# The key stacks of the second attention move from SyncE's DMA queue to GpSimd's

## The chip, the cores and the metric

One Trainium2 chip, all eight cores, one program on each. Two cores share a sequence of 512 tokens; each computes everything up to the second attention for the whole sequence and from there on the queries of its own half. There is no communication between cores. The metric is the device time in microseconds of the slowest core.

## What is computed

A macaron block in float32 on x of 4 x 512 x 512, with 32 heads of 16 dimensions; the change lies in the second attention:

```python
x = x + 0.5 * _L0_ffn_ref(_layernorm(x), ...)      # routed low-rank
x = x + _L0_attn_ref(_layernorm(x), ...)           # one key/value head, alibi, causal
x = x + 0.5 * _L0_ffn_ref(_layernorm(x), ...)
x = x + 0.5 * _L1_ffn_ref(_layernorm(x), ...)      # dense + mixed low-rank experts
x = x + _L1_attn_ref(_layernorm(x), ...)           # 32 key heads, alibi, causal, biases
x = x + 0.5 * _L1_ffn_ref(_layernorm(x), ...)
```

and there, per head, `softmax(q k^T / 4 + alibi + causal) v`, with the maximum of each row subtracted ahead of the exponential.

## The kernel before

The program is written engine by engine: five instruction streams with semaphores between them, each in the order of its code. Names that end in 0 belong to the first attention, those with 1 to the second (tag `h_`).

Projections of the second attention come in four chunks of 128 columns (8 heads), keys and queries in turn: K0, Q0, K1, Q1, K2, Q2, K3, Q3 (`HEAD1`). TensorE projects a chunk, ScalarE copies the high part of each number into `k_parts1` or `q_parts1` (line 755), VectorE the rest, the low part (line 949), and GpSimd stores both parts to DRAM, to `spread_k` (512 KB) and `spread_q1` (256 KB), in `store_parts` (line 352). Both stores of a chunk raise `spread_out[c % 2]`. The parts buffers hold two chunks, so ScalarE's copies of chunks 2 and 3 wait for the stores of chunks 0 and 1.

The scores are worked in eight units of four heads. A unit needs a stack: `Qs1_i` and `Ks1_i`, three of each, in which the rows are high and low parts of the 16 dimensions one under the other, with two rows of slopes or positions at the top and two of maxima at the bottom, so that one matmul over 128 rows gives an exact score with its alibi term and its maximum. `load_stack` (line 1200) fills stack n % 3: three DMAs for the queries (128, 8 and 64 KB), two for the keys (16 rows, 128 KB, and 32 rows, 256 KB), and adds 16 to `loaded[n % 3]` for each. It waits for both stores of the chunk, and from stack 3 on until the scores of unit n - 3 are done (`s_ready`).

TensorE computes each score tile twice: first with 126 rows for the maximum (line 517; masks on 519), which VectorE reduces (`maxima`, line 963) and splits (`split_max`, lines 973 and 975), TensorE turns (line 529), ScalarE copies (line 764), and SyncE sends by DMA into the stack's last two rows (`load_max`, line 1214); then with 128 rows (line 547, masks 549) for the exponentials (line 772) and the product with the values (line 562). The maxima of unit n + 2 are begun inside unit n, and there the first matmul waits for stack n + 2 (`stack_loaded`).

SyncE's stream in the second attention, per unit n: the maxima of n + 1; for n of 1 to 4 two blocks of the output weights, 256 KB each (`w_o1`, line 1253, which lie in the place of `w_v1` and bear its name in the profile); for even n from 2 the store of the inverse sums (line 1232), which waits for VectorE's reciprocal, and this for the sums of `pack`; `load_stack` of n + 3; for even n the load of the inverses; then `pack` (lines 1225 and 1227), which takes the sums and outputs of unit n apart. One DMA queue takes its transfers in the order of issue. GpSimd has nothing in its stream there but the eight stores of `store_parts`; from chunk 2 on the K store first waits until stack c - 1 is loaded.

Of the kernel before, what the change touches and what calls it, by code (L numbers as in the profile page):

```python
# [22 lines left out]
F32 = mybir.dt.float32  # L23
# [16 lines left out]
HEADS, HD = 32, 16  # L40
# [9 lines left out]
UH = 4  # L50
UNITS = HEADS // UH
CH = P // HD
CHUNKS = HEADS // CH
STACKS = 3
PART0 = 2
# [36 lines left out]
class Attention:  # L92
# [32 lines left out]
ATT1 = Attention(  # L125
    "h_", True, OWN,
    [(0, (0, 1)), (0, (2, 3))] + [(1, (j,)) for j in range(UH)], 4,
    [(kt, (0, 1, 2, 3)) for kt in range(QT)],
    (2, 2, 4, 4), (1, 2, 3, 4), 7)


def macaron(nc, w, out):
# [8 lines left out]
    def sem(name):  # L141
        return ctx.enter_context(nc.semaphore(name))

    def sems(tag, names):
        return {n: sem(tag + n) for n in names.split()}
# [4 lines left out]
    def dram(name, shape):  # L150
        return nc.dram_tensor(name, shape, F32, kind="Internal").ap()

    with ctx:
# [41 lines left out]
        def pair(name, shape):  # L195
# [31 lines left out]
        w_base, Qs1, Ks1, w_q1 = then[0:2], then[3:6], then[6:9], then[9:11]  # L227
# [24 lines left out]
        spread_k = dram("spread_k", (CHUNKS, 2 * HD, CH, SEQ))  # L252
# [14 lines left out]
        zeroed1, keys1_in, ones_in, own_in, stored = (  # L267
            sem(n) for n in ("zeroed1", "keys1_in", "ones_in", "own_in", "stored"))
# [11 lines left out]
        AT = {}  # L280
        for at in (ATT0, ATT1):
            s = sems(at.tag, "proj hi_done lo_done ready bank_read s_split max_split rows_out max_in s_ready exp_done pv_done o_done "
                             "gathered inverted inv_out inv_in norm_done s_norm out_done x_done " + ("s_bias" if at.own_k else "kv_in v_in v_ready v_read"))
            s["spread_out"] = [sem(f"{at.tag}spread_out{i}") for i in range(2)]
            s["loaded"] = [sem(f"{at.tag}loaded{i}") for i in range(STACKS)]
            s["packed"] = [sem(f"{at.tag}packed{i}") for i in range(2)]
            AT[at.tag] = s

# [27 lines left out]
        def chunk_parts(at, kind, c):  # L316
            parts = q_parts0 if not at.own_k else q_parts1 if kind == "Q" else k_parts1
            return parts[:, 2 * (c % 2):2 * (c % 2) + 2, :]
# [23 lines left out]
                eng.wait_ge(s["bank_read"], at.max_at[item] + 1)  # L342

        def stack_loaded(eng, at, n):
            loads = 5 if at.own_k else 3
            eng.wait_ge(AT[at.tag]["loaded"][n % STACKS], (n // STACKS + 1) * loads * 16)

        def store_parts(eng, at, i, kind, c):

            eng.wait_ge(AT[at.tag]["lo_done"], i + 1)  # L350
            dst = spread_q[at.tag][c, 2:, :, :] if kind == "Q" else spread_k[c]
            eng.dma_start(dst.rearrange("(i d) h t -> (d h) i t", i=2), chunk_parts(at, kind, c).bitcast(F32)  # L352
                          ).then_inc(AT[at.tag]["spread_out"][c % 2], 16)
# [7 lines left out]
        with nc.Block() as block:  # L361
            @block.tensor
            def _(pe):
# [139 lines left out]
                def max_scores(at, n, lo, hi):  # L503

                    s = AT[at.tag]
                    for g in range(lo, hi):
                        if g == 0:
                            stack_loaded(pe, at, n)
                        item = ("A", n, g)
                        if at.at[item] >= 3:  # L510
                            item_read(pe, at, at.items[at.at[item] - 3])
                        qt, heads = at.groups[g]
                        wide, mask = at.keys(g), causal_own if at.own_k else causal
                        masked = SHARERS * P if at.own_k else P
                        view = turning[at.at[item] % 3][:, 0:len(heads) * wide].rearrange("p (h k) -> p h k", k=wide)
                        for i, j in enumerate(heads):
                            pe.matmul(view[:, i, :], queries(at, n)[0:MAX0, j, tile_of(qt)],  # L517
                                      keys(at, n, j, MAX0, slice(0, wide)), start=i == 0, stop=False)
                        pe.matmul(view[:, :, wide - masked:wide], identb[:],  # L519
                                  mask[:].unsqueeze(1).broadcast_to([P, len(heads), masked]),  # L520
                                  start=False, stop=True).then_inc(s["ready"], 1)
# [597 lines left out]
            def _(pool):  # L1119
# [9 lines left out]
                def split_half(i):  # L1129
# [17 lines left out]
                    if name not in places:  # L1147
                        for p in range(2):
                            pool.dma_start(cut_dram[name][p, :, :, cols], cut[p][:].bitcast(F32)).then_inc(cut_stored, 16)

                pool.memset(ident[:], 0.0).then_inc(zeroed, 1)
                pool.memset(identb[:], 0.0).then_inc(zeroed, 1)
                pool.iota(part_i[:], [[0, 1]], base=0, channel_multiplier=1).then_inc(iotas, 1)
# [28 lines left out]
                    pool.memset(vv1[:, t, :, :, 1], 1.0).then_inc(ones_in, 1)  # L1182
                for i, (kind, c) in enumerate(HEAD1):
                    if kind == "K" and c >= 2:
                        pool.wait_ge(AT["h_"]["loaded"][c - 1], 5 * 16)
                    store_parts(pool, ATT1, i, kind, c)

            @block.sync
            def _(sp):
# [3 lines left out]
                def load_stack(at, n):  # L1193
                    s, c, h = AT[at.tag], n // 2, (n % 2) * UH
                    sp.wait_ge(s["spread_out"][c % 2], (2 if at.own_k else 1) * (c // 2 + 1) * 16)
                    if n >= STACKS:
                        sp.wait_ge(s["s_ready"], (n - STACKS + 1) * len(at.pieces))

                    def load(stack, src, row, lo, hi):
                        sp.dma_start(stack[n % STACKS][row:row + hi - lo, :, :].bitcast(F32),  # L1200
                                     src[c, lo:hi, h:h + UH, :]).then_inc(s["loaded"][n % STACKS], 16)

                    Q = Qs1 if at.own_k else Qs0
                    load(Q, spread_q[at.tag], 2, 2, 2 + 2 * HD)
                    load(Q, spread_q[at.tag], 0, 0, 2)
                    load(Q, spread_q[at.tag], 2 + 2 * HD, 2, 2 + HD)
                    if at.own_k:
                        load(Ks1, spread_k, PART0, 0, HD)
                        load(Ks1, spread_k, PART0 + HD, 0, 2 * HD)

                def load_max(at, n):
                    s = AT[at.tag]
                    sp.wait_ge(s["rows_out"], n + 1)
                    sp.dma_start(queries(at, n)[MAX0:P, :, :].bitcast(F32), nm_rows[:, 0:at.queries].bitcast(F32)
                                 ).then_inc(s["max_in"], 16)
# [77 lines left out]
                s = AT["m_"]  # L1293
# [108 lines left out]
```

## Time and profile before

| | |
|---|---|
| median of three runs | 387.33 us (384.87 to 388.95) |
| the profiled execution | 386.67 us |
| span of its slowest core (core 5) | 384.9 us |
| spans of the eight cores | 374.2 to 384.9 us |
| TensorE busy on core 5 | 322.9 us (84%) |
| VectorE, ScalarE, GpSimd busy | 209.1, 110.5, 79.2 us |
| second attention, first stack load to last unit's scores, core 5 | 259.58 to 344.52 us |
| chain that ended last, DMA's share of the span | 16%, of it `Ks<-spread_k` 5% and `Qs<-nm_rows` 5% |
| DMA queues | SyncE 23.33 MB, GpSimd 12.58 MB |

A span is from the first to the last instruction of a core, and the profiled time lies 1.8 us above the longest. Rows of the profile name the tiles without their numbers: `Ks<-spread_k` is a load of a key stack, `Qs<-nm_rows` that of the maxima. The clock in the views is TensorE's granted clock, 1.00 being 2.4 GHz and 0.50 being 1.2 GHz.

### The profile page before, as it was taken

The page shows a single profiled execution, that of the slowest core. Times are in us where ns is not written, and L with a number is a line of the kernel's source. Part 1 is how long each engine was busy: PE and PEld are TensorE (multiplying, and loading weights), DVE is VectorE, ACT ScalarE, POOL GpSimd, SP SyncE. Part 2 cuts the span into 40 slices and gives each one's busy share as a digit, 9 for nine tenths or more (in the row PEclk, how much of TensorE's full clock was granted, in tenths as well). Part 3 has the DMA queues.
Part 4 walks back from the last instruction along what each step waited for, and adds up shares of the span by engine and source line. Part 5 has one row for each costly group of instructions (what it writes and reads, how often), then busy time and mean ns, then how long its engine had stood idle before and what let it go on. Part 6 is the DMA issues. An engine that isn't in the chain of part 4 may idle for free.

```text
span 384.9 us, 5350 instructions; the slowest of 8 cores (374.2 to 384.9 us)
## 1 busy us (share of the span) xinstructions
PE 322.9 (84%) x2008; PEld 214.1 (56%) x2008; DVE 209.1 (54%) x579; ACT 110.5 (29%) x187; POOL 79.2 (21%) x76
## 2 busy tenths in 40 slices
PE   1797837699989999898589999996689697989596
PEld 1657735344555555445456867895456364655274
DVE  5996419365757577108988265222635373531832
ACT  1340402235544554610121102231024132342010
POOL 7003845455754000000900000030300000000000
PEclk9998978599999999999899969999989897799759
DMA  7960296735744130100500011028905847300001
GB/s 179 217 182 2 61 296 171 266 111 169 225 133 111 32 72 16 32 0 0 221 7 3 2 28 27 2 108 186 221 10 109 159 115 139 75 14 12 0 2 55
DMA packets 16584, 36.26 MB, mean 94 GB/s; under 512 B 4945, under 2 KB 6481, under 8 KB 15514
## 3 DMA queue, kind: packets, MB, share of 16 engines
q1 hardware_dynamic: 13070, 23.33, 25.1%
q0 software_dynamic: 3488, 12.58, 10.2%
q8 instruction: 16, 0.26, 0.3%
q14 instruction: 10, 0.08, 0.1%
HBM read 23.69 MB, written 10.23 MB: 88 GB/s over the span
## 4 chain that ended last, share of the span: by engine, by line
PE 58%; DVE 18%; DMA 16%; SPq 2%; ACT 2%; issue 2%; POOL 0%; ACTq 0%
PE Y L367 11%; PE S L547 9%; PE Y L517 8%; PE Y L562 7%; PE S L367 6%; DMA Ks<-spread_k 5%; DMA Qs<-nm_rows 5%; PE Y L519 3%; DVE neg_max L963 3%; PE S L549 3%; PE S L385 3%; DMA Qs<-spread_q 2%; PE Y L393 2%; DMA x<-in_x 2%; DVE ln_stats L846 2%
## 5 line engine op out<-in xcount | busy, mean ns | idle before, releaser
L963 DVE TENSOR_REDUCE neg_max<-Y 128x1 f32<-128x512 f32 (+3 forms) x136 | 82.6, 654 | 64.7 <-PE Y L519 64.2
L772 ACT ACTIVATE probs<-S 128x1024 f32<-128x1024 f32 (+2 forms) x80 | 62.0, 805 | 35.5 <-PE S L549 35.3
L517 PE MATMUL Y<-k_all,Qs 126*128 126x128 f32 (+3 forms) x128 | 40.1, 416 | 5.8 <-DMA Qs<-spread_q 5.8
L547 PE MATMUL S<-Qs,k_all 128*128 128x512 f32 (+1 forms) x88 | 36.4, 478 | 5.5 <-DMA Qs<-nm_rows 5.0
L562 PE MATMUL Y<-probs,vv 128*32 128x128 f32 (+5 forms) x512 | 39.8, 387 | 1.2 <-ACT probs L772 1.2
L549 PE MATMUL S<-causal_t,identb 128*128 128x128 bf16 (+2 forms) x136 | 35.1, 258 | 0.0
L517 PE MATMUL Y<-Ks,Qs 126*128 126x256 f32 (+1 forms) x64 | 25.7, 491 | 9.4 <-DMA Ks<-spread_k 9.4
L517 PEld LDWEIGHTS Y<-k_all,Qs 126*128 126x128 f32 x128 | 25.1, 215 | 9.1 <-issue 8.4
L547 PEld LDWEIGHTS S<-Qs,k_all 128*128 128x128 f32 x88 | 17.9, 203 | 19.2 <-issue 9.9
L393 PE MATMUL Y<-ident,xhat 128*128 128x128 f32 x88 | 14.3, 309 | 15.9 <-DVE xhat L860 15.9
L547 PE MATMUL S<-Qs,Ks 128*128 128x256 f32 (+3 forms) x128 | 23.9, 312 | 3.7 <-DMA Qs<-nm_rows 3.7
L547 PEld LDWEIGHTS S<-Qs,Ks 128*128 128x128 f32 x128 | 19.6, 205 | 8.8 <-issue 5.1
L519 PE MATMUL Y<-causal,identb 128*128 128x128 bf16 (+2 forms) x88 | 23.9, 272 | 0.0
L393 PEld LDWEIGHTS Y<-ident,xhat 128*128 128x128 f32 x88 | 11.6, 160 | 19.0 <-DVE xhat L860 9.7
L517 PEld LDWEIGHTS Y<-Ks,Qs 126*128 126x128 f32 x64 | 14.3, 234 | 12.3 <-DMA Ks<-spread_k 6.6
L549 PEld LDWEIGHTS S<-causal_t,identb 128*128 128x128 bf16 x136 | 13.5, 99 | 13.3 <-issue 7.9
L869 DVE TENSOR_TENSOR act_low<-Y,act_high 128x512 fp32r<-128x512 f32 x14 | 9.1, 686 | 19.6 <-ACT act_high L713 19.6
L787 ACT COPY o_raw<-Y 128x512 f32<-128x512 f32 (+1 forms) x16 | 7.7, 480 | 41.9 <-PE Y L562 41.9
L352 POOL DMA_DIRECT2D spread_k<-k_parts x4 | 2.9, 728 | 76.9 <-DVE k_parts L949 62.9
L519 PE MATMUL Y<-causal_own,identb 128*128 128x256 bf16 (+1 forms) x48 | 18.1, 378 | 0.0
L1180 POOL MEMSET Ks<- 128x2048 f32 x3 | 5.6, 1897 | 59.7 <-PE Y L367 59.7
L764 ACT CAST nm_rows<-Y 8x512 fp32r<-8x512 f32 (+1 forms) x16 | 7.5, 469 | 35.3 <-PE Y L529 35.3
(211 smaller groups left out, 626.9 us busy)
## 6 DMA issues: line engine op xcount, KB each, us to landing
spread_q<-q_parts SPq DMA_DIRECT2D x4, 512.0 KB, 4.8
Qs<-spread_q SPq DMA_DIRECT2D x8, 256.0 KB
Qs<-spread_q SPq DMA_DIRECT2D x16, 128.0 KB
spread_k<-k_parts POOLq DMA_DIRECT2D x4, 512.0 KB, 3.7
Ks<-spread_k SPq DMA_DIRECT2D x8, 256.0 KB
x<-in_x SPq DMA_DIRECT2D x4, 256.0 KB, 5.1
w_q<-in_wq SPq DMA_DIRECT2D x1, 1024.0 KB, 10.3
w_o<-in_wo SPq DMA_DIRECT2D x1, 1024.0 KB, 11.9
```

The source lines that it names most:

```text
L367: last = pe.matmul(dst, a, b, start=start and i == 0, stop=stop and i == len(factors) - 1)
L385: pe.matmul(Z[3].rearrange("p (k q) -> p k q", q=P), identb[:], identb[:].unsqueeze(1).broadcast_to([P, 512 // P, P]), start=True, stop=True)
L393: last = pe.transpose(Y[t][:, k * P:(k + 1) * P], xhat[:, t, k * P:(k + 1) * P], ident[:])
L517: pe.matmul(view[:, i, :], queries(at, n)[0:MAX0, j, tile_of(qt)], keys(at, n, j, MAX0, slice(0, wide)), start=i == 0, stop=False)
L519: pe.matmul(view[:, :, wide - masked:wide], identb[:], mask[:].unsqueeze(1).broadcast_to([P, len(heads), masked]), start=False, stop=True) ...
L547: pe.matmul(bank[:, b:b + together, :], keys(at, n, j, P, tile_of(kt)), queries(at, n)[:, j:j + together, kt * at.width:at.queries], start ...
L549: last = pe.matmul(bank[:, :, 0:at.width], identb[:], causal_t[:, 0:at.width].unsqueeze(1).broadcast_to([P, each, at.width]), start=False, ...
L562: last = pe.matmul(pO[32 * j:32 * (j + 1), kt * at.width:at.queries], v, probs[kt % 2][:, j, 0:at.queries - kt * at.width], start=kt == 0, ...
L772: act.activation(probs_of(at, kt, heads), scores_view(at, i), ACT.Exp, scale=SCORE_SCALE).then_inc(s["exp_done"], 1)
L787: act.copy(o_raw[:, n % 2, 0:at.queries], pO[:, 0:at.queries]).then_inc(s["o_done"], 1)
L869: dve.tensor_tensor(act_low[:, :, tile_of(t)], Y[t][:].rearrange("p (k q) -> p k q", k=KC), act_high[:, :, tile_of(t)].bitcast(F32), ALU.s ...
L963: dve.tensor_reduce(neg_max[:, qt, heads[0]:heads[0] + m], turning[at.at[item] % 3][:, 0:m * wide].rearrange("p (h k) -> p h k", h=m), AX. ...
```

## The change

The two key DMAs leave `load_stack` and become `load_keys` in GpSimd's stream, with a semaphore of their own for each stack, `keys_loaded`; TensorE waits for both. GpSimd issues the keys of stacks 0 and 1 right behind the stores of chunk 0, those of stack 2 behind the stores of chunk 1, and those of stacks 3 to 7 behind the last store. The sizes, the places and the data are the same. SyncE keeps the queries, the maxima, the output weights and the packing.

```diff
             s["loaded"] = [sem(f"{at.tag}loaded{i}") for i in range(STACKS)]
+            s["keys_loaded"] = [sem(f"{at.tag}keys_loaded{i}") for i in range(STACKS if at.own_k else 0)]
...
         def stack_loaded(eng, at, n):
-            loads = 5 if at.own_k else 3
-            eng.wait_ge(AT[at.tag]["loaded"][n % STACKS], (n // STACKS + 1) * loads * 16)
+            eng.wait_ge(AT[at.tag]["loaded"][n % STACKS], (n // STACKS + 1) * 3 * 16)
+            if at.own_k:
+                eng.wait_ge(AT[at.tag]["keys_loaded"][n % STACKS], (n // STACKS + 1) * 2 * 16)
...
+                def load_keys(n):
+                    s, c, h = AT["h_"], n // 2, (n % 2) * UH
+                    pool.wait_ge(s["spread_out"][c % 2], 2 * (c // 2 + 1) * 16)
+                    if n == 0:
+                        pool.wait_ge(keys1_in, 2 * UH * STACKS * 16)
+                    if n >= STACKS:
+                        pool.wait_ge(s["s_ready"], (n - STACKS + 1) * len(ATT1.pieces))
+                    for row, hi in ((PART0, HD), (PART0 + HD, 2 * HD)):
+                        pool.dma_start(Ks1[n % STACKS][row:row + hi, :, :].bitcast(F32), spread_k[c, 0:hi, h:h + UH, :]
+                                       ).then_inc(s["keys_loaded"][n % STACKS], 16)
...
                 for i, (kind, c) in enumerate(HEAD1):
                     if kind == "K" and c >= 2:
-                        pool.wait_ge(AT["h_"]["loaded"][c - 1], 5 * 16)
+                        pool.wait_ge(AT["h_"]["loaded"][c - 1], 3 * 16)
+                        pool.wait_ge(AT["h_"]["keys_loaded"][c - 1], 2 * 16)
                     store_parts(pool, ATT1, i, kind, c)
+                    if kind == "Q" and c < 2:
+                        for n in range(2 * c, min(2 * c + 2, STACKS)):
+                            load_keys(n)
+                for n in range(STACKS, UNITS):
+                    load_keys(n)
...
-                    if at.own_k:
-                        load(Ks1, spread_k, PART0, 0, HD)
-                        load(Ks1, spread_k, PART0 + HD, 0, 2 * HD)
```

GpSimd's stream at the start of the second attention, before the change: all eight stores of the parts, keys and queries in turn.

```order
L352 DMA spread_k<-k_parts1 128x2x512 [waits h_lo_done]
L352 DMA spread_q1<-q_parts1 128x2x256 [waits h_lo_done]
L352 DMA spread_k<-k_parts1 128x2x512 [waits h_lo_done]
L352 DMA spread_q1<-q_parts1 128x2x256 [waits h_lo_done]
L352 DMA spread_k<-k_parts1 128x2x512 [waits h_lo_done,h_loaded1]
```

The same place with the change:

```order
L354 DMA spread_k<-k_parts1 128x2x512 [waits h_lo_done]
L354 DMA spread_q1<-q_parts1 128x2x256 [waits h_lo_done]
L1161 DMA Ks1_0<-spread_k 16x2048 [waits keys1_in,h_spread_out0]
L1161 DMA Ks1_0<-spread_k 32x2048
L1161 DMA Ks1_1<-spread_k 16x2048 [waits h_spread_out0]
L1161 DMA Ks1_1<-spread_k 32x2048
L354 DMA spread_k<-k_parts1 128x2x512 [waits h_lo_done]
L354 DMA spread_q1<-q_parts1 128x2x256 [waits h_lo_done]
L1161 DMA Ks1_2<-spread_k 16x2048 [waits h_spread_out1]
L1161 DMA Ks1_2<-spread_k 32x2048
L354 DMA spread_k<-k_parts1 128x2x512 [waits h_lo_done,h_keys_loaded1,h_loaded1]
```

The stores of chunk 1 now stand behind four key loads and behind the wait for the stores of chunk 0 (`h_spread_out0`), those of chunk 2 behind the keys of stack 2.

SyncE's stream in unit 1 of the second attention, before the change: the maxima, two blocks of `w_o1`, stack 4 (in place 1), and the packing.

```order
L1214 DMA Qs1_2<-nm_rows 2x4x256 [waits h_rows_out]
L1253 DMA w_v1_high<-w_o1_cut 128x512 [waits pq_v_done]
L1253 DMA w_v1_low<-w_o1_cut 128x512
L1200 DMA Qs1_1<-spread_q1 32x1024 [waits h_s_ready,h_spread_out0]
L1200 DMA Qs1_1<-spread_q1 2x1024
L1200 DMA Qs1_1<-spread_q1 16x1024
L1200 DMA Ks1_1<-spread_k 16x2048
L1200 DMA Ks1_1<-spread_k 32x2048
L1225 DMA sums<-o_raw 64x1x16 [waits h_o_done]
L1227 DMA oT<-o_raw 64x256
```

The same place with the change:

```order
L1229 DMA Qs1_2<-nm_rows 2x4x256 [waits h_rows_out]
L1268 DMA w_v1_high<-w_o1_cut 128x512 [waits pq_v_done]
L1268 DMA w_v1_low<-w_o1_cut 128x512
L1219 DMA Qs1_1<-spread_q1 32x1024 [waits h_s_ready,h_spread_out0]
L1219 DMA Qs1_1<-spread_q1 2x1024
L1219 DMA Qs1_1<-spread_q1 16x1024
L1240 DMA sums<-o_raw 64x1x16 [waits h_o_done]
L1242 DMA oT<-o_raw 64x256
```

The two key loads are gone from between the queries and the packing; the queries stay behind `w_o1`.

## Rows read from the trace of the kernel before

**Rows 1.** Spans and mean granted TensorE clock of the cores.

```profile
core 2: 381.6 us, clock 0.909
...
core 5: 384.9 us, clock 0.910
```

**Rows 2.** Core 5, TensorE in time: start us, us, instruction [idle before <-releaser].

```profile
267.76 0.72 PE L517 MATMUL Y<-Ks,Qs 126*128 126x256 f32 x2 [3.17 <-DMA Ks<-spread_k]
...
280.12 0.47 PE L547 MATMUL S<-Qs,Ks 128*128 128x256 f32 x2 [2.82 <-DMA Qs<-nm_rows]
...
288.94 0.50 PE L547 MATMUL S<-Qs,Ks 128*128 128x256 f32 x2
...
304.87 0.50 PE L517 MATMUL Y<-Ks,Qs 126*128 126x256 f32 x2 [3.70 <-DMA Ks<-spread_k]
...
323.74 0.79 PE L517 MATMUL Y<-Ks,Qs 126*128 126x256 f32 x2 [2.54 <-DMA Ks<-spread_k]
...
337.62 0.50 PE L547 MATMUL S<-Qs,Ks 128*128 128x256 f32 x2
...
344.52 0.50 PE L547 MATMUL S<-Qs,Ks 128*128 128x256 f32 x2 [0.90 <-DMA Qs<-nm_rows]
```

**Rows 3.** Core 5, stretches: busy us of each engine, clock, DMA share, GB/s.

```profile
262.50:272.00 9.50, 6.33 (x28) 4.80 (x28) 3.12 (x5) 0.69 (x1) 0.00 (x0) 0.82 0.97 153
273.50:278.50 5.00, 2.26 (x12) 1.38 (x12) 4.30 (x9) 0.36 (x1) 1.63 (x3) 1.00 0.94 303
...
301.00:305.00 4.00, 0.30 (x3) 0.14 (x2) 0.00 (x0) 0.88 (x3) 0.00 (x0) 1.00 0.81 136
305.00:308.50 3.50, 3.50 (x18) 1.84 (x18) 2.41 (x5) 0.00 (x0) 0.00 (x0) 0.55 0.66 166
344.50:350.00 5.50, 4.96 (x41) 3.45 (x42) 1.26 (x3) 2.32 (x3) 0.00 (x0) 1.00 0.08 25
```

**Rows 4.** Core 2, TensorE in time: scores of units 0, 1 and 7 begin.

```profile
282.64 0.47 PE L547 MATMUL S<-Qs,Ks 128*128 128x256 f32 x2 [1.34 <-DMA Qs<-nm_rows]
...
289.93 0.50 PE L547 MATMUL S<-Qs,Ks 128*128 128x256 f32 x2
...
341.41 0.50 PE L547 MATMUL S<-Qs,Ks 128*128 128x256 f32 x2 [0.97 <-DMA Qs<-nm_rows]
```

**Rows 5.** Core 5, SyncE's DMA issues in unit 1, in time.

```profile
293.85 0.66 SPq L1214 DMA_DIRECT2D Qs<-nm_rows  x1
294.55 0.46 SPq L1253 DMA_DIRECT2D w_v_high<-w_o_cut  x1
...
295.58 1.12 SPq L1200 DMA_DIRECT2D Qs<-spread_q  x3
296.74 0.87 SPq L1200 DMA_DIRECT2D Ks<-spread_k  x2
```

**Rows 6.** Core 5, DMA queues between 49 and 57 us: packets, MB, share.

```profile
q0 software_dynamic: 402, 1.46, 65.9%
q1 hardware_dynamic: 283, 1.02, 37.7%
```

**Rows 7.** Start of the attention, in time: core 2, then core 5.

```profile
265.01 0.72 POOL L352 DMA_DIRECT2D spread_k<-k_parts  x1 [1.19 <-DVE k_parts L949]
...
266.31 1.14 SPq L1200 DMA_DIRECT2D Qs<-spread_q  x3
...
272.44 0.75 DVE L949 SCALAR_TENSOR_TENSOR k_parts<-S,b_qk,k_parts 128x512 fp32r<-128x512 f32 x1 [2.53 <-ACT k_parts L755]
273.83 1.89 DVE L963 TENSOR_REDUCE neg_max<-Y 128x2 f32<-128x512 f32 x3 [0.64 <-PE Y L519]
...
278.39 0.39 DVE L973 CAST nm_parts<-neg_max 128x8 fp32r<-128x8 f32 x1
...
259.58 1.08 SPq L1200 DMA_DIRECT2D Qs<-spread_q  x3
...
274.62 0.17 DVE L973 CAST nm_parts<-neg_max 128x8 fp32r<-128x8 f32 x1
```

## The prediction, made blind

> **What bounds the kernel now.** I read the spans of the cores first, since the time is the slowest core's: core 5 with 384.9 us, core 2 three microseconds behind [rows 1]. The profiled execution took 386.67 us, 1.8 more than core 5's span. Then TensorE in the second attention on core 5 [rows 2]: the first matmul of each unit's scores marks the unit. The last interval, from 337.62, takes 6.90 us with a 0.90 wait in it, and a full unit without a gap takes 7.29 (core 2, 282.64 to 289.93) [rows 4]. Six times 7.3 and one 6.9 make 50.7 us; on core 5 the seven intervals from 280.12 to 344.52 take 64.4. So 13.7 us are lost in this stretch. Only 6.24 of them are idle: 3.70 before stack 4's first key matmul and 2.54 before stack 6's, both ended by a key load. The rest is clock: it is 1.00 in the first of these waits and 0.55 behind it [rows 3], so that the matmuls that follow take longer; a wait of 0.90 at 344.52 drew no such drop (1.00 in the last row there). The first unit (280.12 to 288.94) has 1.5 us of excess of its own, after the start-up's gaps, not after a stack. That leaves 12.2 us behind late stacks on core 5. Core 2 takes 58.8 for the same seven intervals [rows 4]: 8.1 us of excess, and its first unit is clean.
>
> Why is a stack late? SyncE's rows say it [rows 5]: at 293.85 it sends the maxima, then two w_o1 blocks of 256 KB, then the query part (200 KB), then the key part (384 KB) from 296.74. One queue works in order, so the keys land last, at 304.8; TensorE asked at 301.17. While this tail of the stack ran the DMA engines moved 136 GB/s [rows 3]. Stack loads alone run at 153 GB/s with the engines 0.97 busy, but stores of whole tiles at 303 [rows 3]. That a stack load fills the engines' busy share and not their bandwidth is what decides this case. There is one stretch where both queues worked together, 49 to 57 us, with stack loads on SyncE's queue: 1.02 MB on it and 1.46 MB on GpSimd's in 8 us, 128 and 183 GB/s, 311 together [rows 6]. The stack queue kept nearly its own rate and the other came on top.
>
> **The late stacks.** The two key DMAs of each stack leave SyncE's queue. SyncE saves 0.87 us of issue per stack [rows 5]; that is worth only as much as the transfers start earlier. Behind the queries on SyncE's queue 384 KB are gone: at the 136 GB/s of the tail 2.9 us, at 128 3.1 us. The query part then lands 3.0 us earlier, at 301.8, for the request at 301.17: of the 3.70 us wait 0.7 stays, and the 2.54 goes. The keys run on GpSimd's queue from the moment the stack is free (an estimate: 294.1, since the last scores of unit 1 follow the maxima that SyncE sends at 293.85), 1.4 us of issue for two at 0.72 [rows 7], first bytes around 295.3, and 384 KB at 128 GB/s end at 298.4, before the queries. What is late next is thus the query part behind w_o1, by 0 to 1 us. Stacks 5 and 7 have also the inverses ahead of them; the sums that these wait for no longer sit behind the keys. With waits of 0.7 or less I expect no clock drop (the 0.90 had none). Core 5: 12.2 less 0.7; core 2, whose excess is a third smaller: 8.1 less 0.3. If both queues only share the engines, just the earlier start is won (below).
>
> **The start of the attention, which pays.** GpSimd now issues K stack 0 and 1 between the stores of chunk 0 and chunk 1. Before, chunk 1's K store went out at 265.01 on core 2, ahead of SyncE's first stack load at 266.31 [rows 7], which is the instant at which chunk 0 had landed. Now GpSimd waits for that instant, issues four loads (4 x 0.72 = 2.9 us), and only then the two stores of chunk 1. In its queue these lie behind 768 KB of stack loads: 6.1 us at 128 GB/s, from 1.2 after the instant. Then 768 KB of stores at 303 GB/s, 2.6 us: landed 9.9 us after it, or 11.6 if all four loads of 1168 KB share 153 GB/s. Behind these stores waits ScalarE's copy of K chunk 3 (it refills the parts buffer), behind that VectorE's low part, and behind that, on VectorE, the maxima of unit 0. Copy and low part are 1.5 us, six maxima 1.89 twice and gaps, 3.9. So the split of the maxima stands 15.3 to 17.0 after the instant, I take 16.2. Core 2 has it at 12.1 (266.31 to 278.39), with the low part at 272.44 ending only 0.64 ahead of the first maximum [rows 7]: it pays 4.1. Core 5 has it at 15.0 (259.58 to 274.62) [rows 7], since there TensorE waited 3.17 us for stack 0, until 267.76 [rows 2], and the maxima with it: it pays 1.2. Behind the split, maxima to scores took 5.5 us on core 5 and 4.25 on core 2; the chunk 2 stores now go out earlier and leave the maxima's little DMA less to share with, so core 5 gets 1.2 back and core 2 nothing. If the stores overtake as they did before, core 2 pays 2. The later start lets TensorE idle longer, so I give core 2's first unit the 1.5 us at low clock that core 5's has now.
>
> Stack 0 itself lands earlier, but VectorE is the limit by then: nothing. The keys of units 2 to 7 have GpSimd to themselves; what is queued behind their waits there is only the next key load.
>
> **Sum.** Core 5: 384.9 - 12.2 + 0.7 + 1.2 - 1.2 = 373.4. Core 2: 381.6 - 8.1 + 0.3 + 4.1 + 1.5 = 379.4, now the slowest. Plus 1.8: 381.2, against 386.67 a ratio of 0.986; the median of 387.33 lies 0.7 above the profiled execution, and on it that is **381.9 us**. Own range 378 to 385.
>
> **Rivals.**
> The start costs nothing: the stores pass beside the loads, the extra wait is hidden. Core 2 381.6 - 7.8 and 1.8: 375.6, and up to 377 with a slow clock in its first unit; 376 to 378 on the median. For it: where stack 0 was the limit, as on core 5, the copies of chunk 3 had slack. Against: 0.64 on core 2.
>
> The engines are shared: keys and w_o1 slow each other by as much as they overlap. Then only the start is earlier, about 0.9 us per late stack, the clock drops stay, and the start is paid: core 2 381.6 - 1.8 + 4.1 + 1.5 + 1.8 = 387.2, about 388 on the median. For it: the engines' busy share of 0.97 with stack loads alone [rows 3]. Against: 311 GB/s at the same share [rows 6]. The Trainium skill (DMA: Bandwidth & Descriptors, Issuing engines are not separate DMA queues) says that issuing from several engines only saves the sequencer's time; by that rule this rival is the result, and the 128 + 183 GB/s speak against it here.
>
> Slower than before: GpSimd's queue carries 16- and 32-row loads more slowly than SyncE's does. The trace has no such load on it; its whole-tile transfers run at 183 to 303 GB/s. At 51 GB/s instead of 128 the two stacks ahead of chunk 1's stores take 15.3 us instead of 6.1, and a key stack lands 7.7 us after its start, 1.8 late on core 5, so that half of the gain goes: core 2 381.6 - 4.0 + 4.1 + 9.2 + 1.5 + 1.8 = 394.2, about 395. It decides from about 55 GB/s down.
>
> That the change doesn't do what it says: the queries stay behind w_o1, so a stack could be as late without its keys. That is the 0 to 1 us above; for it to take the whole gain the keys' tail would have to cost the queue no time, against 136 GB/s at 0.81 busy [rows 3].
>
> **Chances.** Forecast 0.50, start free 0.13, engines shared 0.22, slow key loads 0.15. The range leaves out the last and a tip of the others: 375 to 389. A measurement of this kernel can tell about 1% from no change, here 383.5 and 391.2. Below 383.5 lie the first rival and most of the forecast: 0.55; between them the rest of the forecast and the shared engines: 0.30; above: 0.15.
>
> **What would show it.** In the changed profile: no wait above 1 us on a key load at stacks 4 and 6, and the clock at 1.00 through units 2 to 5, seven intervals at 51 to 54 us. GpSimd's chunk 1 stores 3 to 5 us later, and the split of the maxima about 16 us after the first stack load on every core, with the first unit at low clock on more cores. More than 150 + 200 GB/s on both queues together when keys and w_o1 overlap. I am wrong if the queries behind w_o1 are late by more than 1.5 us, if the clock falls in these units with no wait ahead of it, or if the maxima come more than 18 us after the instant.

## The result, and the profile after

| | before | after |
|---|---|---|
| median of four runs each | 388.14 us (384.87 to 389.34) | 394.84 us (393.20 to 396.14) |
| ratio, 95% interval | | 1.018 (1.011 to 1.026) |
| profiled execution | 386.67 us | 393.20 us |

Slower by 6.7 us, where I had forecast 5.4 us less, and outside my range of 375 to 389. Repeated later beside other kernels it gave 1.019. Some executions of most of these kernels are slower on the cores of one die, at a lower clock; the medians below take in all executions and the ratios only those without it, so a ratio is not always the quotient of the medians. The slowest core is now core 7, with 2 and 5 close behind (spans and clock of the changed kernel, against [rows 1]):

```profile
core 2: 389.5 us, clock 0.888
...
core 5: 387.3 us, clock 0.909
...
core 7: 391.4 us, clock 0.901
```

I cut every core's timeline at four places and averaged over the eight cores, since which core is slowest differs from run to run:

| mean of eight cores, us | before | after |
|---|---|---|
| first stack load to the first split of the maxima | 14.2 (12.1 to 16.1) | 16.5 (16.1 to 17.1) |
| from there to the scores of unit 0 | 4.5 | 4.9 |
| scores of unit 0 to those of unit 7, seven intervals | 61.7 | 67.0 |
| the rest | 39.4 | 39.3 |
| in the seven intervals: TensorE waits for a stack (key or query part) | 4.3 | 3.4 |
| TensorE waits for VectorE's maxima to free a bank | 0.4 | 4.3 |
| VectorE waits for the inverses (`den<-inv`) | 2.2 | 8.8 |
| granted clock | 0.90 | 0.87 |

The first split is VectorE's first split of the maxima (`split_max`), the scores of a unit are its first matmul with 128 rows. The sum is 7.9 us: 2.3 + 0.3 at the start, 5.3 in the units. The mean span grew by 5.2 only (379.7 to 384.9), since the first stack load, up to which the two kernels do the same, came 2.7 us earlier in the profile after. A second profile of the changed kernel, below, has 5.3 us in place of the 7.9, and 64.2 in place of the 67.0.

**The start** went as forecast. Core 2 in time (the changed kernel, first split of the maxima), and the split on core 5:

```profile
268.76 0.75 DVE L951 SCALAR_TENSOR_TENSOR k_parts<-S,b_qk,k_parts 128x512 fp32r<-128x512 f32 x1 [8.32 <-ACT k_parts L757]
...
273.15 0.17 DVE L975 CAST nm_parts<-neg_max 128x8 fp32r<-128x8 f32 x1
```

```profile
277.76 0.17 DVE L975 CAST nm_parts<-neg_max 128x8 fp32r<-128x8 f32 x1
```

SyncE's first stack load stood at 256.83 on core 2 and 260.68 on core 5, so the split comes 16.3 and 17.1 us behind it, against 12.1 and 15.0 before [rows 7]. GpSimd's rows on core 7 show why (its first stack load is at 261.81):

```profile
257.65 0.74 POOL L354 DMA_DIRECT2D spread_k<-k_parts  x1 [61.75 <-DVE k_parts L951]
...
262.07 2.00 POOL L1161 DMA_DIRECT2D Ks<-spread_k  x4 [2.79 <-DMA spread_q<-q_parts]
264.07 0.76 POOL L354 DMA_DIRECT2D spread_k<-k_parts  x1
264.82 0.74 POOL L354 DMA_DIRECT2D spread_q<-q_parts  x1
273.48 1.03 POOL L1161 DMA_DIRECT2D Ks<-spread_k  x2 [7.91 <-DMA spread_q<-q_parts]
```

Chunk 1's stores wait behind four key loads and have landed at 273.5, 11.7 us after that load (11.1 to 12.0 over the cores); ScalarE's copy of K chunk 3 waits for them, VectorE's low part for the copy, unit 0's maxima for the low part.

**The units** are where it went wrong. TensorE on core 7, the changed kernel, against [rows 2]:

```profile
283.63 0.47 PE L549 MATMUL S<-Qs,Ks 128*128 128x256 f32 x2 [1.00 <-DMA Qs<-nm_rows]
304.18 0.51 PE L519 MATMUL Y<-Ks,Qs 126*128 126x256 f32 x2 [1.03 <-DMA Qs<-spread_q]
312.62 0.51 PE L519 MATMUL Y<-Ks,Qs 126*128 126x256 f32 x2 [0.86 <-DMA Qs<-spread_q]
320.42 0.79 PE L519 MATMUL Y<-Ks,Qs 126*128 126x512 f32 x1 [5.68 <-DVE neg_max L965]
```

Waits on key loads, as those of 3.70 and 2.54 us on core 5 before, are gone; a wait on the query part stands in their place, on every core (2.4 to 5.0 us in total after unit 0's scores, the longest 1.3 to 2.7). But there is a new wait, of 5.68 us, and it isn't for a stack. SyncE's issues on the same core around it:

```profile
303.84 0.46 SPq L1268 DMA_DIRECT2D w_v_high<-w_o_cut  x1
304.34 0.43 SPq L1268 DMA_DIRECT2D w_v_low<-w_o_cut  x1
304.81 0.43 SPq L1247 DMA_DIRECT2D inv<-sums  x1
305.34 1.13 SPq L1219 DMA_DIRECT2D Qs<-spread_q  x3
312.07 0.66 SPq L1256 DMA_DIRECT2D den<-inv  x1
...
313.95 0.67 SPq L1229 DMA_DIRECT2D Qs<-nm_rows  x1
```

and before, on core 7, at the same place:

```profile
303.29 0.46 SPq L1253 DMA_DIRECT2D w_v_high<-w_o_cut  x1
303.79 0.43 SPq L1253 DMA_DIRECT2D w_v_low<-w_o_cut  x1
305.77 0.32 SPq L1232 DMA_DIRECT2D inv<-sums  x1
...
308.28 0.66 SPq L1241 DMA_DIRECT2D den<-inv  x1
```

The store of the inverses carries 8 KB. SyncE loads them back (`den<-inv`) only when it has landed, and its packing and the next maxima stand behind that load. The store stands behind two `w_o1` blocks in both kernels. Before, it had landed 2.5 us after its issue, now 7.24 us. The chain of waits of core 7 names it:

```profile
304.81 7.24 DMA inv<-sums
312.07 5.74 DMA den<-inv
317.83 0.44 DVE oT L994
...
319.76 0.61 DVE neg_max L965
320.42 0.79 PE Y L519
...
330.94 6.79 DMA inv<-sums
337.75 3.02 DMA den<-inv
```

VectorE's multiplication by the inverses (`oT<-oT,den`) waits for the load, and the next maxima stand behind it in VectorE's stream, so TensorE can't have its banks back. VectorE on core 7:

```profile
317.83 0.42 DVE L994 TENSOR_TENSOR oT<-oT,den 128x256 f32<-128x256 f32 x1 [7.26 <-DMA den<-inv]
...
340.78 0.42 DVE L994 TENSOR_TENSOR oT<-oT,den 128x256 f32<-128x256 f32 x1 [5.39 <-DMA den<-inv]
```

Why the store lands late, the DMA issues of core 7 between 285 and 335 us tell (KB each, median us from issue to landing); before, then after:

```profile
w_v_high<-w_o_cut SPq DMA_DIRECT2D x4, 256.0 KB, 3.2
w_v_low<-w_o_cut SPq DMA_DIRECT2D x4, 256.0 KB, 4.2
...
inv<-sums SPq DMA_DIRECT2D x2, 8.0 KB, 2.9
```

```profile
Ks<-spread_k POOLq DMA_DIRECT2D x5, 256.0 KB, 6.1
w_v_high<-w_o_cut SPq DMA_DIRECT2D x4, 256.0 KB, 4.8
w_v_low<-w_o_cut SPq DMA_DIRECT2D x4, 256.0 KB, 7.1
Ks<-spread_k POOLq DMA_DIRECT2D x5, 128.0 KB, 3.9
...
inv<-sums SPq DMA_DIRECT2D x2, 8.0 KB, 7.0
```

Over the eight cores the second `w_o1` block takes 4.3 us before (3.4 to 5.2) and 7.1 after (6.4 to 8.1), the store in units 2 and 4 3.6 (2.0 to 5.3) and 6.8 (5.9 to 7.4). Keys and weights now run at the same time and slow each other: GpSimd issues a stack's keys within 0.2 us of SyncE's first `w_o1` block on core 7, in units 1 and 2. In 298 to 303 us on core 7, with both at work, the engines moved this (busy us of each engine, clock, DMA share, GB/s), after, then before, where one queue did it all; then the stretch after the wait of 5.68 us:

```profile
298.00:303.00 5.00, 5.00 (x53) 3.48 (x52) 2.64 (x6) 2.35 (x4) 0.00 (x0) 1.00 0.93 207
```

```profile
298.00:303.00 5.00, 4.60 (x44) 3.04 (x42) 2.09 (x5) 2.72 (x6) 0.00 (x0) 1.00 1.04 188
```

```profile
318.00:327.00 9.00, 6.58 (x35) 3.96 (x35) 5.65 (x12) 2.21 (x3) 0.00 (x0) 0.50 0.29 67
```

Not 150 + 200 GB/s, and behind the new wait the clock is at 0.50, where it was 0.55 behind the old one [rows 3].

### The profile page after: what moved, and what is told of

Same layout as the page of the kernel before. It is cut to its first block, busy times and chain, and to the rows that moved or that the text cites. A ratio compares the mean times of both kernels' runs of the same rounds, so it can differ in the third digit from the quotient of the medians.

```text
span 391.4 us, 5357 instructions; the slowest of 8 cores (375.5 to 391.4 us)
## 1 busy us (share of the span) xinstructions
PE 325.7 (83%) x2008; PEld 214.6 (55%) x2008; DVE 207.9 (53%) x579; ACT 110.8 (28%) x187; POOL 86.7 (22%) x92
## 4 chain that ended last, share of the span: by engine, by line
PE 56%; DMA 18%; DVE 17%; SPq 3%; ACT 3%; issue 2%; POOL 1%; ACTq 0%; POOLq 0%
PE Y L369 10%; PE S L549 10%; PE Y L519 7%; PE Y L564 6%; PE S L369 6%; DMA Qs<-nm_rows 5%; DMA spread_q<-q_parts 4%; DMA inv<-sums 4%; DVE neg_max L965 3%; PE Y L521 3%; PE S L551 3%; PE S L387 3%; DMA den<-inv 2%; PE Y L442 2%; DMA Qs<-spread_q 2%
## 5 line engine op out<-in xcount | busy, mean ns | idle before, releaser
L519 PE MATMUL Y<-k_all,Qs 126*128 126x128 f32 (+3 forms) x128 | 40.9, 427 | 6.5 <-DMA Qs<-spread_q 6.5
L519 PE MATMUL Y<-Ks,Qs 126*128 126x256 f32 (+1 forms) x64 | 26.6, 502 | 15.4 <-DVE neg_max L965 11.2
L519 PEld LDWEIGHTS Y<-k_all,Qs 126*128 126x128 f32 x128 | 26.3, 224 | 9.5 <-issue 9.0
L549 PE MATMUL S<-Qs,Ks 128*128 128x256 f32 (+3 forms) x128 | 24.9, 321 | 1.9 <-DMA Qs<-nm_rows 1.9
L519 PEld LDWEIGHTS Y<-Ks,Qs 126*128 126x128 f32 x64 | 14.6, 238 | 18.8 <-DVE neg_max L965 11.9
L549 PEld LDWEIGHTS S<-Qs,Ks 128*128 128x128 f32 x128 | 20.4, 213 | 7.2 <-issue 3.5
L1161 POOL DMA_DIRECT2D Ks<-spread_k x16 | 8.0, 503 | 55.9 <-PE S L551 45.2
L1193 POOL MEMSET Ks<- 128x2048 f32 x3 | 5.6, 1897 | 56.1 <-PE Y L369 56.1
```

Source lines behind the costliest of these rows:

```text
L549: pe.matmul(bank[:, b:b + together, :], keys(at, n, j, P, tile_of(kt)), queries(at, n)[:, j:j + together, kt * at.width:at.queries], start ...
L1161: pool.dma_start(Ks1[n % STACKS][row:row + hi, :, :].bitcast(F32), spread_k[c, 0:hi, h:h + UH, :]).then_inc(s["keys_loaded"][n % STACKS], 16)
```

## The experiments

The theories, by the letters that the expectations use: **A**, most of the loss is in the units, where `w_o1` runs slower beside the keys and the store of the inverses behind it makes SyncE and VectorE wait, and the start costs 2 to 3 us beside it; **B**, the loss is the start, later maxima and what they do to the clock; **C**, the forecast's gain is there as soon as the start is repaired. Two more have no letter there: **D**, GpSimd's queue is in itself a slow carrier of such loads; **E**, it isn't the keys but `w_o1` ahead of the stacks that makes them late. Ratios are against the kernel before on the same chip. Means over eight cores are given as start / seven intervals, where start is the first row of the table above (before: 14.2 / 61.7; after: 16.5 / 67.0), each from one profiled execution. Waits are those between the scores of unit 0 and of unit 7, as in that table.

**The change in halves.** Only stacks 3 to 7 get their keys from GpSimd:

```diff
                     if kind == "Q" and c < 2:
-                        for n in range(2 * c, min(2 * c + 2, STACKS)):
-                            load_keys(n)
...
+                    if at.own_k and n < STACKS:
+                        for row, hi in ((PART0, HD), (PART0 + HD, 2 * HD)):
+                            sp.dma_start(Ks1[n % STACKS][row:row + hi, :, :].bitcast(F32), ...).then_inc(s["keys_sp"][n % STACKS], 16)
```

> Only the keys of stacks 3 to 7 go by GpSimd's queue; those of stacks 0 to 2 are issued by SyncE as before, so GpSimd's stores of chunk 1 are not held up. Theory A (the loss is in the units: the little store of the inverse sums now lies behind w_o1 on SyncE's queue, w_o1 runs slower beside the keys, and SyncE and VectorE both wait for it): nearly all of the loss in the units stays, the start's goes: 390 to 392 us, with VectorE waiting 5 us or more for the inverses ahead of its normalising. Theory B (the loss is the start, 4 us of later maxima, and what it does to the clock): as the kernel before, 387 to 389, with the split of the maxima 12 to 15 us after the first stack load. Theory C (the forecast's gain is there once the start is repaired): 382 to 384.

Measured: 389.00 us, ratio 1.011 (1.005 to 1.016), 14.7 / 62.9; the start is repaired, VectorE still waits 6.5 us for the inverses, and no gain appears. C is refuted, and B alone too, as the ratio's interval lies above 1.

The other half, stacks 0 to 2 from GpSimd and 3 to 7 from SyncE (`for n in range(STACKS, UNITS): load_keys(n)` goes, the two DMAs stand in `load_stack` under `n >= STACKS`):

> The other half: only the keys of stacks 0 to 2 go by GpSimd's queue, those of stacks 3 to 7 by SyncE as before. Theory A: the start alone costs 2 to 3 us, 390 to 391, and VectorE waits for the inverses no longer than in the kernel before (5.8 us in one place on its slowest core). Theory B: the whole loss is here, 393 to 395. Both expect the split of the maxima 15.5 to 17 us after the first stack load, as in the changed kernel.

Measured: 392.65 us (385.42 to 398.36, five runs), too wide for a ratio, with 16.7 / 62.4. So it was run again:

> Only the keys of stacks 0 to 2 by GpSimd's queue, again. The split of the maxima came 16.7 us after the first stack load, 2.5 later than before, and the units were as before: ratio 1.005 to 1.012 if the start's price passes through to the end; 1.000 if the cores absorb it.

Measured: 389.96 us, ratio 1.008 (1.003 to 1.013), 16.8 / 61.1. The halves cost 1.1% and 0.8% and the whole 1.8%: within their intervals they add up, and each is a loss. That is A. Which half is the larger neither the ratios tell nor the timelines: units against start, it is 5.3 against 2.6 us in the first profile of the changed kernel and 2.5 against 2.9 in the second.

**The start alone.** The changed kernel with chunk 1's stores ahead of all key loads:

```diff
-                    if kind == "Q" and c < 2:
-                        for n in range(2 * c, min(2 * c + 2, STACKS)):
+                    if (kind, c) == ("Q", 1):
+                        for n in range(STACKS):
                             load_keys(n)
```

> All keys by GpSimd's queue as in the changed kernel, but the stores of chunk 1 are issued ahead of the key loads of stacks 0, 1 and 2. Theory A: the start's part goes and the units' part stays, 390 to 392. Theory B: 387 to 389. Either way the split of the maxima comes 12 to 15 us after the first stack load; if it stays at 16, the stores' place is not what delays it.

Measured: 393.06 us, ratio 1.017 (1.011 to 1.023), 14.7 / 65.2. The start is back to within 0.5 us of before, but the time is hardly better than the changed kernel's: the inverses' chain is still there (VectorE waits 8.2 us). By the halves about 1.010 was due. What the start gives back (2.5 us of 392, 0.6%) is about what intervals of 0.6% either way hide, so this run alone shows it in the timeline and not in the time.

**What delays the inverses.** The changed kernel with SyncE's store of the inverses ahead of the `w_o1` blocks:

```diff
                         load_max(at, n + 1)
+                        if n % 2 == 0 and n >= 2:
+                            store_inverses(at, n // 2 - 1)
                         if at.own_k and 1 <= n <= KC:
...
-                        if n % 2 == 0 and n >= 2:
-                            store_inverses(at, n // 2 - 1)
```

> The changed kernel with the store of the inverse sums ahead of the two w_o1 blocks in units 2 and 4; the queries stay behind w_o1. Theory A in its narrow form (the inverse store behind w_o1 is the units' loss): VectorE's wait for the inverses falls from 8.8 us on average to 3 or less, the seven intervals from 67 to about 62 us, 389 to 391 us in all. If the queries behind w_o1 are the loss: the stack waits of 3.4 us on average stay and the seven intervals stay above 65 us.

Measured: 388.94 us, ratio 1.005 (0.998 to 1.012), 16.8 / 60.8. TensorE's wait for VectorE's maxima falls from 4.3 to 0.7 us, VectorE's for the inverses from 8.8 to 3.6, and the store lands in 3.6 us over the cores (2.8 to 3.9), as in the kernel before. Yet `w_o1` is still slow (second block 6.3 us, 5.7 to 6.8) and stack waits are no less (4.0). SyncE on core 7:

```profile
305.28 0.34 SPq L1247 DMA_DIRECT2D inv<-sums  x1
305.66 2.04 SPq L1270 DMA_DIRECT2D w_v_high<-w_o_cut  x1
...
310.06 0.66 SPq L1256 DMA_DIRECT2D den<-inv  x1
```

One store moved gives back 6.2 us of the seven intervals (3.4 against the changed kernel's second profile, below). A holds in its narrow form: the loss in the units is the inverses' chain, not the keys themselves. With both repairs together, the last two edits in one kernel:

> The changed kernel with the stores of chunk 1 ahead of the key loads and the inverse store ahead of the w_o1 blocks. If the start and the inverse chain are the whole loss: ratio 0.99 to 1.005 to the kernel before, split of the maxima 14 to 15 us after the first stack load, seven intervals 60 to 62 us. If there is a third cost: 1.01 or more, with both repaired in the trace.

Measured: 385.10 us, ratio 0.996 (0.990 to 1.001), 15.3 / 60.0. Both losses are undone but for 1.1 us at the first split, and no gain is left that can be told from none. The kernel before with its store of the inverses ahead of `w_o1` was not run; if that gains too, the second queue is worth less than nothing.

**Without `w_o1`'s traffic.** Two kernels that leave the loads of the output weights out (and TensorE's wait for them), the changed one and the one before:

```diff
-                        if at.own_k and 1 <= n <= KC:
-                            if n == 1:
-                                sp.wait_ge(F["q_"]["v_done"], QT)
-                            for p in range(2):
-                                sp.dma_start(w_o1[p][:, n - 1, :].bitcast(F32), cut_dram["w_o1"][p, :, n - 1, :]
-                                             ).then_inc(cut_in["w_o1"], 16)
```

> Leaves out the eight loads of w_o1 in the units and the wait for them, so the output projection uses the value weights that lie there (the result is not the reference's); otherwise the changed kernel. With nothing else on the queues, the seven unit intervals are the price of the stack loads alone on two queues. If the loss in the units comes from w_o1 beside the keys and ahead of the inverses, they fall from 67 us to 56 or less and VectorE waits less than 4 us for the inverses. If the keys on GpSimd's queue are slow by themselves, they stay above 60.

> The same left out of the kernel before (the result is not the reference's either): keys on SyncE. If one queue is as good as two for the stack loads, the seven intervals are within 1.5 us of the other kernel's without w_o1; if the second queue helps where the keys don't share with w_o1, they are 2 us or more longer here. Either way below 57, since with w_o1 last they were 55.9.

Measured: 381.50 us, ratio 0.982 (0.974 to 0.990), 16.6 / 56.0, with the changed kernel; 378.52 us, 0.972 (0.964 to 0.980), 13.2 / 54.0, with the one before. `w_o1` costs the kernel before 2.8%, most of it in the seven intervals (61.7 to 54.0). And with no `w_o1` for the keys to get away from, the changed kernel is still the slower one: the ratios are one point apart, though their intervals overlap, and over the cores it is 3.4 us at the start and 2.0 in the units, 0.9 of them in unit 0. The DMA issues of core 7 without `w_o1`, changed kernel, then before:

```profile
Ks<-spread_k POOLq DMA_DIRECT2D x4, 256.0 KB, 5.3
Ks<-spread_k POOLq DMA_DIRECT2D x4, 128.0 KB, 3.9
...
inv<-sums SPq DMA_DIRECT2D x3, 8.0 KB, 3.7
```

```profile
inv<-sums SPq DMA_DIRECT2D x3, 8.0 KB, 1.6
```

The 8 KB store takes longer as soon as the keys are on the other queue, and no `w_o1` is in it: 3.6 us in place of 1.5 in unit 2 and 4.7 in place of 3.3 in unit 4, over the cores; in unit 6, where no stack is loaded, it takes 1.6 in both. With it goes another order: on one queue the keys follow the store, on two they are issued ahead of it, on every core. Unit 2 on core 7, changed kernel, then before:

```profile
296.04 0.97 POOL L1159 DMA_DIRECT2D Ks<-spread_k  x2 [6.34 <-PE S L549]
...
296.19 0.46 SPq L1245 DMA_DIRECT2D inv<-sums  x1
```

```profile
289.88 0.46 SPq L1230 DMA_DIRECT2D inv<-sums  x1
...
291.61 0.88 SPq L1198 DMA_DIRECT2D Ks<-spread_k  x2
```

Against D: the keys' 384 KB are there 5.3 us after their second issue, and 6.1 with `w_o1` beside them, which is 72 and 63 GB/s, latency included, above the 55 from which that rival decides; and in the units of the changed kernel TensorE waits on no core for a key load, only for the query part on SyncE's queue. D isn't what decides, though these loads do come well below the 128 GB/s that I had taken.

**Another order for `w_o1`.** In SyncE's unit the two blocks go last, behind queries, inverses and packing; first in the changed kernel, then with stacks 0 to 2 back on SyncE, then with all keys on SyncE, the kernel before and nothing but this:

```diff
-                        if at.own_k and 1 <= n <= KC:
...
                         pack(at, n)
+                        if at.own_k and 1 <= n <= KC:
+                            if n == 1:
+                                sp.wait_ge(F["q_"]["v_done"], QT)
+                            for p in range(2):
+                                sp.dma_start(w_o1[p][:, n - 1, :].bitcast(F32), cut_dram["w_o1"][p, :, n - 1, :]
+                                             ).then_inc(cut_in["w_o1"], 16)
```

> The changed kernel with the two w_o1 blocks of units 1 to 4 issued at the end of SyncE's unit, behind the query part, the inverses and the packing. Theory A: the inverse store lands within 3 us, VectorE's wait for the inverses falls below 2 us, the query part no longer makes a stack late: at least 5 us faster than the changed kernel, 386 to 390. Theory B: no change from the changed kernel, 394 to 396, as the start is the same.

> Late keys by GpSimd's queue, keys of stacks 0 to 2 by SyncE, and the two w_o1 blocks at the end of SyncE's unit. If start and units add (start plus 2.7 us per core in the changed kernel, units minus 4 with the weights last): faster than the kernel before by about 4 us, ratio 0.988 to 0.995, the seven unit intervals at 57 to 59 us on average, split of the maxima 14 to 15 us after the first stack load. If the gain of the weights' place needs the late start (theory B's clock): no difference from the kernel before.

> Control: the kernel before, all keys by SyncE, with only the two w_o1 blocks moved to the end of SyncE's unit. If the second queue brings something of its own in the units, this one stays behind the run with late keys by GpSimd by 2 us or more (seven intervals above 59 us). If it is the order on SyncE's queue alone that makes a stack late, the two are equal, and TensorE waits for a key load of stack 4 or 6 less than 1 us here too.

> The kernel before with the w_o1 blocks at the end of SyncE's unit, again: 0.975 to 0.99 of the kernel before. A ratio above 0.995 would say that the first run overstated it.

| keys by GpSimd | us | ratio | start / seven | TensorE waits for a stack |
|---|---|---|---|---|
| all | 388.53 | 1.008 (1.002 to 1.014) | 16.8 / 57.7 | 0.0 |
| stacks 3 to 7 | 384.19 | 0.993 (0.987 to 0.999) | 14.1 / 59.1 | 0.2 |
| none | 381.00 | 0.983 (0.972 to 0.993) | 13.7 / 55.9 | 0.8 |
| none, again | 382.39 | 0.980 (0.973 to 0.987) | 13.8 / 56.1 | 0.9 |

E holds: with `w_o1` last, TensorE waits for stacks 0.8 to 0.9 us in all (4.3 before), with the keys still last in SyncE's queue. Keys on GpSimd's queue then cost time, 1.0 to 1.3 points with stacks 3 to 7 alone. The first row falls short of its expectation: the store of the inverses lands in 3.6 and 4.7 us (units 2 and 4), not within 3, VectorE waits 3.0 us for the inverses, not below 2, and it is one point faster than the changed kernel, some 4 us and not 5.

Between the second and the third row TensorE's wait for the maxima's load differs, 3.2 against 1.0 us: with `w_o1` last, the maxima stand right behind it on SyncE's queue. Why keys on the other queue make them later isn't shown; `w_o1` itself lands as fast in both (second block 3.5 and 3.7 us over the cores).

**`w_o1` on GpSimd's queue.** The kernel before, with its eight blocks issued by GpSimd in one go behind unit 0's first scores:

```diff
+                pool.wait_ge(F["q_"]["v_done"], QT)
+                pool.wait_ge(AT["h_"]["s_ready"], 1)
+                for k in range(KC):
+                    for p in range(2):
+                        pool.dma_start(w_o1[p][:, k, :].bitcast(F32), cut_dram["w_o1"][p, :, k, :]
+                                       ).then_inc(cut_in["w_o1"], 16)
```

> The other exchange: the kernel before with its keys on SyncE, and all eight w_o1 blocks on GpSimd's queue, issued in one go when unit 0's first scores are done, while the DMA engines are idle. If what makes a stack late is the w_o1 blocks ahead of it on the queue: no wait above 1 us for a stack, seven intervals at 53 to 56 us, start as before, ratio 0.98 to 0.99. If it is the keys' own transfer time: waits of 2 us and more at stacks 4 and 6 stay, ratio 1.00.

Measured: 389.45 us, ratio 1.007 (1.003 to 1.011), 14.5 / 60.8. Stack waits fall to 0.3 us, as expected if `w_o1` makes stacks late, but the gain in time doesn't come: unit 0 takes 12.1 us (8.6 before) and TensorE waits 4.9 us for the maxima's load (0.9 before), beside the burst of 2 MB. Core 5, the stretch of the burst, and TensorE behind it:

```profile
286.00:292.00 6.00, 6.00 (x38) 3.73 (x34) 1.60 (x4) 1.24 (x3) 2.07 (x4) 0.52 0.91 303
```

```profile
296.81 0.80 PE L547 MATMUL S<-Qs,Ks 128*128 128x256 f32 x2 [3.25 <-DMA Qs<-nm_rows]
```

**The changed kernel again**, beside the two without `w_o1`:

> The changed kernel again, beside the others on this chip: ratio to the kernel before 1.01 to 1.026, with the inverse store landing after about 7 us in units 2 and 4. A ratio below 1.005 would say that the loss depends on the chip.

Measured: 394.28 us, ratio 1.019 (1.011 to 1.027), 17.0 / 64.2; VectorE waits 5.9 us for the inverses, TensorE 3.2 for the maxima, and the store lands in 6.1 us (4.9 to 6.8). The loss is there again, smaller in the units than in the first profile.

## Why the prediction was wrong

**What bounds the kernel** was right in its kind: late stacks and the clock behind them. Without `w_o1` the seven intervals take 54.0 us over the cores, and with it last 55.9, against my 50.7 for none lost. But of the two things ahead of the last key byte, `w_o1` and the queries, it was `w_o1` that made the stack late, and the change left it there.

**The start** was right: 16.2 us from the first stack load to the split (15.3 to 17.0), measured 16.5 (16.1 to 17.1), stores landed after 9.9 to 11.6, measured 11.7 on core 7. Core 2 was to pay 4.1 and pays 4.2. Three things were off. Core 5 paid 2.1 us, not 1.2, and got 0.9 of its 1.2 back (split to scores 4.7 us in place of 5.5), though not by my reason: the stores of chunk 2 went out no earlier (12.5 us behind the first stack load over the cores, 11.9 before). Core 2's first unit took 11.9 us, where I gave it 1.5 more than 7.3; over the cores the first unit is the same (8.9 and 8.6), and one of 11.8 us stands in the trace of before too, on core 6. Key loads cost 0.50 us of issue, not 0.72.

**The late stacks** is the step that failed, at the sentence that the keys run at 128 GB/s beside the other queue, from [rows 6]. Eight microseconds of whole-tile stores beside stack loads don't show what whole-tile weights do beside them. Here the two shared about 200 GB/s, and each took longer: `w_o1` from 4.3 to 7.1 us, so the queries behind it came up to 2.7 us late, where I had 0 to 1 and had called 1.5 the point at which I am wrong, and the stack waits fell by only 0.9 us over the cores. In the sum, this was to give core 2 7.8 us and core 5 11.5. Core 2's seven intervals took 71.8 us, where the sum has 52.5, and core 5's 65.9, where it has 52.9.

By itself that comes to the rival of shared engines, 388 on the median, a ratio of 1.002: the changed kernel with only the store of the inverses moved has keys beside `w_o1` and pays for the start, and measures 1.005 (0.998 to 1.012). The Trainium skill says the same (DMA: Bandwidth & Descriptors, Issuing engines are not separate DMA queues: transfers issued by different engines interleave on the same 16 DMA engines, and only sequencer time is saved); by that rule the change saves 0.87 us of SyncE's time a stack. The trace agrees in that keys and `w_o1` each take longer beside the other, and the 0.996 (0.990 to 1.001) after both repairs leaves room for no more than such a saving. I had given this rival 0.22 on the strength of a single stretch.

What took the time beyond 388 stood in my text in one clause, that the sums "no longer sit behind the keys", with no price: a term put at nothing, and the second step that failed. The inverses' chain got no price because in the trace of before it cost little (VectorE waits 2.2 us). I had looked at what the keys stand ahead of in SyncE's queue, and not at what stands behind the transfers that they would now slow. SyncE's stream holds a store, a wait for its landing, and behind that wait the load of the inverses, the packing and the next maxima. The store took 3.1 us more, VectorE waited 6.6 us more for the inverses over the seven intervals, and TensorE 3.9 us more for VectorE's maxima.

**The rivals.** The slow key loads named about 395, next to the 394.8 measured, but for another reason: its terms were two key stacks that take 15.3 us ahead of chunk 1's stores, where these had landed after 11.1 to 12.0 in all, and TensorE waiting for key stacks in the units, which it does on no core. So the nearness of its number is luck. A free start is refuted by the second table. The last rival, that a stack could be as late without its keys since the queries stay behind `w_o1`, came true in the main: the stack waits went from 4.3 to 3.4 us. I had let it take the gain only if the keys' tail cost the queue no time; instead `w_o1` took up what the tail gave back.

**What stays open.** Why an 8 KB store takes 3.6 us instead of 1.5 with keys on the other queue and no `w_o1`: that it does is shown, and that the keys are issued ahead of it, but not by itself that this order is the cause. How much of the 5.3 us in the units is the waits and how much the clock behind them is an estimate: the waits of TensorE in the seven intervals grew by 3.9 - 0.9 - 0.1 (maxima's load) = 2.9 us, and the remaining 2.4 go with a clock of 0.87 instead of 0.90, which in 67 us is 2.2. And why the repaired start alone brought the ratio only from 1.018 to 1.017.

## What to carry to other kernels

Before a load goes to a second queue, list the small transfers in the first queue whose landing an engine waits for, and price each at the slower rate of the transfers ahead of it: their latency is what two busy queues cost. A load that is late behind another in one queue is cured by the order in that queue (here 1.8 to 2.0%), sooner than by a second queue. A rate for two queues together is good only for the pair of transfers that it was read from.

## What the runs showed that I had not expected

- An 8 KB store on SyncE's queue in unit 2: 1.5 us with the keys on the same queue and no `w_o1`, 3.6 with the keys on GpSimd's, 2.8 with the keys on the same queue and two `w_o1` blocks ahead of it, 6.5 with both (means over the cores).
- A 16- or 32-row key load costs GpSimd 0.50 us to issue (2.00 for four), where a whole-tile store costs it 0.74.
- What the DMA engines move depends on what runs beside what: 303 GB/s with stores of whole tiles [rows 3] and with the burst of `w_o1` on GpSimd's queue, but 207 with weights and key stacks on two queues and 188 with them on one.
